# A recurrence cut into 63 chunks of 50 steps instead of 125 chunks of 25

## The chip, the cores and the metric

One core of one Trainium2 chip. The metric is the device time of one execution of the whole kernel in microseconds; the kernel before takes 4931.54 us (median of 3 runs, 4926.55 to 4933.31).

## The reference, cut to what matters

The program is a graph network with eight stages over 3125 nodes of 256 features. The change is in one of them, a recurrence that goes through the nodes in their order, with a state of two vectors of 256 numbers:

```
def step(carry, xs):                 # xi, xg, xo = rows of layernorm(x) @ U + b, one step for each node
    h, c = carry
    i = sigmoid(xi + h @ V_i)
    g = tanh(xg + h @ V_c)
    o = sigmoid(xo + h @ V_o)
    c_new = h * c + i * g            # the old h takes the place of a forget gate
    h_new = o * tanh(c_new)
    return (h_new, c_new), h_new
(_, _), hs = lax.scan(step, (0, 0), ...)    # 3125 steps, one after the other
x = x + hs
```

## The kernel before, in words

3125 steps in a row would leave the chip idle, so the kernel cuts the sequence into NC = 125 chunks of L = 25 steps and runs all chunks side by side, one column for each chunk. A **sweep** is L steps of all chunks. After a sweep each chunk's last state becomes the first state of the chunk to its right (`self.H`, `self.C`, with one column more), and the next sweep begins from it. A state forgets where it began, so after enough sweeps nothing changes any more. The kernel makes FREE = 9 sweeps without a look, compares the states that the last two sweeps handed on (lines 1885 to 1898), and makes more sweeps, one at a time, only if some number differs by more than TOL = 2^-18. In the profiled execution there are 225 steps, so nine sweeps and none more.

`gate_inputs` (from line 1902) computes everything that doesn't depend on the state: layer norm, transposes, the products with U, and adds the biases into `XG` [128, L, 6, NC]. Rows 0 to 5 of `XG` are i0, i1, o0, o1, g0, g1 (g is `c` in the weights' names; 0 and 1 are the halves of 128 of the 256 features). `recurrence_out` (line 1968) puts the results `HS` back into rows of nodes: ScalarE copies at line 1981, TensorE transposes at 1993, VectorE additions at 2002.

**One step of a sweep** (`Sweeps.run`) uses three engines, each with its own list of instructions written out by hand. Three semaphores order them: `gated` (TensorE has finished a bank), `acted` (ScalarE has finished something) and `stepped` (VectorE has).

- TensorE: six PSUM banks, in this order: g0, i0, g1, i1, o0, o1. Each bank already holds its gate's inputs, and two products (`product`, line 1807), one for each half of the old h, are added to it.
- ScalarE: a copy of the two output gates' inputs into banks 4 and 5 (1843), then g0, i0, g1, i1 (1833), tanh of c's half 0 (1838), o0, o1, tanh of c's half 1.
- VectorE: h*c (1874), then for half 0 i*g (1860) and c (1862), a copy of the next step's inputs into banks 0 and 1 (1856), the same two operations for half 1, h of half 0, h of half 1 (1866), and the copy of the next inputs into banks 2 and 3.

What frees TensorE for the next step is h of half 0: o0 times the tanh of c's half 0:

```
1865                e.wait_ge(acted, 9 * n + 7 + 2 * x)
1866                e.tensor_tensor(self.new_h(n)[:, x, :], Gt[:, 2 + x, :], t3[:, x, :],
```

Of the kernel before, what the change touches and what calls it, by code (L numbers as in the profile page):

```python
# [4 lines left out]
N, E, D = 3125, 50000, 256  # L5
# [1704 lines left out]
    k.over()  # L1710

L, NC = 25, 125
FREE = 9

def recurrence(k):

    nc = k.nc  # L1720
    with ExitStack() as ctx:
        XG = k.sb(ctx, [128, L, 6, NC])
        HS = k.sb(ctx, [128, L, 2, NC])
        V = k.sb(ctx, [128, 2, 6, 128])
        gate_inputs(k, XG, V)
        k.over()
        state = Sweeps(k, ctx, XG, HS, V)
        state.run(FREE, False)
        more = nc.values_load(state.go_on[0:1, 0:1], min_val=0, max_val=1)
        nc.all_engine_barrier(sem_only=True)  # L1730
        with nc.If(more == 1):
            with nc.Fori(0, 4):
                some = nc.values_load(state.go_on[0:1, 0:1], min_val=0, max_val=1)
                nc.all_engine_barrier(sem_only=True)
                with nc.If(some == 1):
                    with nc.Fori(0, (NC - FREE) // 4):
                        flag = nc.values_load(state.go_on[0:1, 0:1], min_val=0, max_val=1)
                        nc.all_engine_barrier(sem_only=True)
                        with nc.If(flag == 1):
                            state.run(1, True)  # L1740
        recurrence_out(k, HS)
    k.over()

class Sweeps:

# [30 lines left out]
    def run(self, sweeps, again):  # L1779
# [23 lines left out]
        with k.block() as block:  # L1803
            @block.tensor
            def _(e):
                def product(n, b, row, y):
                    return e.matmul(k.PS[:, b, 0:NC], V[:, y, row, :], self.old_h(n)[:, y, :], start=False,  # L1807
                                    stop=y == 1, skip_group_check=True)

                for n in range(steps):  # L1810
                    e.wait_ge(stepped, 9 * n if n > 0 else 1)
                    product(n, 0, 4, 0)
                    product(n, 1, 0, 0)
                    if n > 0:
                        e.wait_ge(stepped, 9 * n + 1)
                    product(n, 0, 4, 1).then_inc(gated, 1)
                    product(n, 1, 0, 1).then_inc(gated, 1)
                    e.wait_ge(stepped, 9 * n + 2)
                    for b, row in ((2, 5), (3, 1)):
                        product(n, b, row, 0)  # L1820
                        product(n, b, row, 1).then_inc(gated, 1)
                    e.wait_ge(acted, 9 * n + 1)
                    for b, row in ((4, 2), (5, 3)):
                        product(n, b, row, 0)
                        product(n, b, row, 1).then_inc(gated, 1)
                e.wait_ge(stepped, 9 * steps + 7)
                e.transpose(k.PS[0:1, 7, 0:128], df[:, 2:3], k.ident[:, :]).then_inc(gated, 1)

            @block.scalar
            def _(e):  # L1830
                def gate(n, b, row):
                    e.wait_ge(gated, 6 * n + b + 1)
                    e.activation(Gt[:, row, :], k.PS[:, b, 0:NC],  # L1833
                                 ACT.Tanh if row >= 4 else ACT.Sigmoid).then_inc(acted, 1)

                def state(n, x):
                    e.wait_ge(stepped, 9 * n + 5 + 3 * x)
                    e.activation(t3[:, x, :], self.new_c(n)[:, x, :], ACT.Tanh).then_inc(acted, 1)

                for n in range(steps):  # L1840
                    if n > 0:
                        e.wait_ge(acted, 9 * n - 1)
                    e.activation(k.PS[:, 4:6, 0:NC], XG[:, n % L, 4:6, :], ACT.Copy).then_inc(acted, 1)
                    gate(n, 0, 4)
                    gate(n, 1, 0)
                    gate(n, 2, 5)
                    gate(n, 3, 1)
                    state(n, 0)
                    gate(n, 4, 2)
                    gate(n, 5, 3)  # L1850
                    state(n, 1)

            @block.vector
            def _(e):
                def inputs(n, x):
                    e.tensor_copy(k.PS[:, 2 * x:2 * x + 2, 0:NC], XG[:, n % L, 2 * x:2 * x + 2, :]).then_inc(stepped, 1)

                def state(n, x):
                    e.wait_ge(acted, 9 * n + 3 + 2 * x)
                    e.tensor_tensor(t2[:, x, :], Gt[:, x, :], Gt[:, 4 + x, :], ALU.mult).then_inc(stepped, 1)  # L1860
                    e.wait_ge(stepped, 9 * n + 4 + 3 * x)
                    e.tensor_tensor(self.new_c(n)[:, x, :], t1[:, x, :], t2[:, x, :], ALU.add).then_inc(stepped, 1)

                def output(n, x):
                    e.wait_ge(acted, 9 * n + 7 + 2 * x)
                    e.tensor_tensor(self.new_h(n)[:, x, :], Gt[:, 2 + x, :], t3[:, x, :],  # L1866
                                    ALU.mult).then_inc(stepped, 1)

# [2 lines left out]
                for n in range(steps):  # L1871
                    if n > 0:
                        e.wait_ge(stepped, 9 * n + 1)
                    e.tensor_tensor(t1[:, :, :], self.old_h(n), self.old_c(n), ALU.mult).then_inc(stepped, 1)
                    state(n, 0)
                    inputs(n + 1, 0)
                    state(n, 1)
                    output(n, 0)
                    output(n, 1)
                    inputs(n + 1, 1)  # L1880
# [21 lines left out]
def gate_inputs(k, XG, V):  # L1902

    nc, a = k.nc, k.a
    with ExitStack() as c:
# [9 lines left out]

        def views(n):
            g, m6 = items[n]
            size = len(GROUPS[g]) * P
            return (XG[:, :, (1, 3, 4, 5, 0, 2)[m6], 20 * g:20 * g + size // L],
                    k.bank((6 + n) % 8, size).rearrange("p (c s) -> p s c", s=L), bg[:, m6:m6 + 1])  # L1920

        with k.block() as block:
            @block.sync
            def _(e):
                for n, g in enumerate("ioc"):
                    e.dma_start(U[:, :, 2 * n:2 * n + 2, :], a[f"L1_ffn_U_{g}"].rearrange(
                        "(k p) (m n) -> p k m n", p=128, m=2)).then_inc(*u_in.by(16))
                    e.dma_start(bg[:, 2 * n:2 * n + 2], a[f"L1_ffn_b_{g}"]).then_inc(*b_in.by(16))
                    e.dma_start(V[:, :, 2 * n:2 * n + 2, :], a[f"L1_ffn_V_{g}"].rearrange(
                        "(k p) (m n) -> p k m n", p=128, m=2)).then_inc(*v_in.by(16))  # L1930
                e.wait_ge(*v_in.at(48))
# [15 lines left out]
            @block.scalar  # L1947
            def _(e):
                norm.scalar(e)
                turned.scalar(e)  # L1950
                e.wait_ge(*b_in.at(48))
                for n in range(0, len(items), 2):
                    out, src, bias = views(n)
                    e.wait_ge(*full.at(n + 1))
                    e.activation(out, src, ACT.Identity, bias=bias).then_inc(*biased[0].by())

            @block.vector
            def _(e):
                norm.vector(e)
                turned.vector(e)  # L1960
                e.wait_ge(*b_in.at(48))
                for n in range(1, len(items), 2):
                    out, src, bias = views(n)
                    e.wait_ge(*full.at(n + 1))
                    e.tensor_scalar(out, src, bias, None, ALU.add).then_inc(*biased[1].by())

def recurrence_out(k, HS):
    nc = k.nc
    with ExitStack() as ctx:  # L1970
        rows = [k.sb(ctx, [128, 2, 2, 5, L]) for _ in range(3)]
        ordered, full, added = k.sig("ordered"), k.sig("order_full"), k.sig("order_added")
        with k.block() as block:
            @block.scalar
            def _(e):
                for i, ts in enumerate(PAIRS):
                    if i >= 3:
                        e.wait_ge(*full.at(i - 2))
                    for n, t in enumerate(ts):
                        for x in range(2):  # L1980
                            m = e.activation(rows[i % 3][:, n, x, :, :].rearrange("p c s -> p s c"),
                                             HS[:, :, x, 5 * t:5 * t + 5], ACT.Copy)
                    m.then_inc(*ordered.by())

            @block.tensor
            def _(e):
                for i, ts in enumerate(PAIRS):
# [3 lines left out]
                    for n, t in enumerate(ts):  # L1991
                        for x in range(2):
                            m = e.transpose(k.PS[0:P, i % 8, n * D + 128 * x:n * D + 128 * x + 128],
                                            rows[i % 3][:, n, x, :, :].rearrange("p c s -> p (c s)"), k.ident[:, :])
                    m.then_inc(*full.by())

            @block.vector
# [1005 lines left out]
```

## Time and profile before

| what | value |
|---|---|
| median of 3 runs | 4931.54 us |
| profiled execution, its own time | 4931.2 us |
| its span, first to last instruction | 4929.4 us |
| TensorE busy in the span | 3675.2 us (75%) |
| VectorE, ScalarE, GpSimd busy | 2854.0, 1612.7, 1370.8 us |
| mean granted TensorE clock | 0.848 of full speed |
| the sweeps, from their first to their last instruction | 2404 to 3168 us of the span |

The busy shares are means over stages with different limits. The change touches one stretch, the sweeps and a little before and after them, so that stretch has to be read by itself: what one step waits for, and how long it takes. Weight loads have an engine name of their own in the trace (PEld) and overlap with matmuls (PE). A matmul's duration includes the way of its results through the array, so that several stand at once; the distance from one start to the next tells the rate.

### The profile page before, as it was taken

What the parts mean: (1) busy time and instruction counts of PE and PEld (TensorE: products, weight loads), DVE (VectorE), ACT (ScalarE), POOL (GpSimd) and SP (SyncE); (2) the same over time, 40 slices, a digit from 0 to 9 for tenths busy, and PEclk for the clock granted to TensorE, in tenths of its full rate; (3) what the DMA queues carried; (4) which work ended last, traced back from release to release, by engine and by line L of the source; (5) the groups of instructions that cost most, each with busy time, mean ns of one, the idle gap of its engine ahead of it and who ended that gap; (6) DMA issues with size and microseconds to landing.
All of it is one profiled execution on the core that took longest, in us unless ns stands there. A gap on an engine that the chain in (4) does not pass through costs nothing. (4 is left out here: it accounts for less than half of the span.)

```text
span 4929.4 us, 65636 instructions
## 1 busy us (share of the span) xinstructions
PE 3675.2 (75%) x22326; PEld 3061.1 (62%) x22326; DVE 2854.0 (58%) x7818; ACT 1612.7 (33%) x4225; POOL 1370.8 (28%) x1316
## 2 busy tenths in 40 slices
PE   3666673863666660797999999799994899967696
PEld 2455553752555550676688888689994567757564
DVE  6788885554777746666477777742215333351544
ACT  1334341211434330563466666521100222220121
POOL 6777751717777710000000000000000222100242
PEclk8777775976777775898999999999996999979797
DMA  5454542234454528210000000043443111144113
GB/s 151 130 145 135 149 116 80 95 98 114 137 149 136 149 81 224 64 39 14 1 1 1 1 1 1 24 120 110 122 115 130 64 34 34 46 123 130 63 65 107
DMA packets 196899, 431.02 MB, mean 87 GB/s; under 512 B 59163, under 2 KB 124767, under 8 KB 196198
## 3 DMA queue, kind: packets, MB, share of 16 engines
q1 hardware_dynamic: 98026, 207.26, 14.9%
q0 software_dynamic: 72128, 180.10, 12.8%
q10 hardware_dynamic: 26418, 39.62, 2.6%
q8 instruction: 167, 2.74, 0.2%
q14 instruction: 160, 1.30, 0.1%
HBM read 343.24 MB, written 87.82 MB: 87 GB/s over the span
## 5 line engine op out<-in xcount | busy, mean ns | idle before, releaser
L787 POOL DMA_INDIRECT sb<-features,sb x850 | 905.7, 1065 | 262.1 <-issue 258.1
L1807 PE MATMUL ps<-sb 128*128 128x125 f32 x5400 | 690.2, 284 | 73.7 <-DVE sb L1866 72.9
L1807 PEld LDWEIGHTS ps<-sb 128*128 128x128 f32 x5400 | 638.0, 192 | 125.9 <-DVE sb L1866 115.0
L2092 PE MATMUL ps<-sb 125*125 125x256 f16 x5000 | 569.7, 275 | 15.8 <-DVE sb L2190 15.8
L2092 PEld LDWEIGHTS ps<-sb 125*125 125x125 f16 x5000 | 557.3, 138 | 21.0 <-issue 16.0
L135 POOL IOTA sb<- 128x56 f32 (+9 forms) x30 | 5.4, 216 | 1683.4 <-POOLq L1549 1623.4
L1833 ACT ACTIVATE sb<-ps 128x125 f32<-128x125 f32 x1350 | 360.7, 276 | 256.5 <-PE ps L1807 256.3
L2824 ACT ACTIVATE sb<-ps,sb 128x128 f32<-128x128 f32 x784 | 221.0, 376 | 604.1 <-PE ps L2749 604.1
L1051 PE MATMUL ps<-sb 128*125 128x260 f32 x1700 | 386.4, 386 | 38.4 <-PEq L1049 37.6
L1051 PEld LDWEIGHTS ps<-sb 128*125 128x125 f32 x1700 | 316.6, 189 | 107.8 <-issue 57.0
L2739 PE MATMUL ps<-sb 128*128 x896 | 374.3, 551 | 6.1 <-DVE sb L2797 1.7
L2761 PE MATMUL ps<-sb 128*128 x1568 | 365.9, 379 | 0.0
L1329 PE MATMUL ps<-sb 125*125 125x257 f32 x1250 | 280.9, 389 | 51.0 <-DVE sb L1308 51.0
L2761 PEld LDWEIGHTS ps<-sb 128*128 128x128 f32 x1568 | 285.0, 190 | 32.2 <-issue 0.3
L1329 PEld LDWEIGHTS ps<-sb 125*125 125x125 f32 x1250 | 240.6, 193 | 91.2 <-issue 29.5
L2712 POOL DMA_INDIRECT rows_y<-sb x168 | 165.9, 987 | 461.8 <-DVE sb L2804 456.6
L585 PE MATMUL ps<-sb 128*125 128x392 bf16 x850 | 257.3, 488 | 45.9 <-PEq L583 45.9
L2797 DVE COPY sb<-ps 128x256 f32<-128x256 f32 (+2 forms) x168 | 131.0, 780 | 202.9 <-PE ps L2739 201.6
L2707 POOL DMA_INDIRECT sb<-rows_x,sb x168 | 162.9, 970 | 307.0 <-POOLq L104 249.5
L585 PEld LDWEIGHTS ps<-sb 128*125 128x125 bf16 x850 | 172.4, 210 | 119.4 <-issue 54.2
L943 DVE TENSOR_TENSOR sb<-sb 128x1560 f32<-128x1560 f32 x150 | 244.9, 1687 | 1.7
L2804 DVE COPY sb<-ps 128x256 f32<-128x256 f32 x168 | 71.3, 424 | 294.1 <-PE ps L2761 294.1
(317 smaller groups left out, 5640.0 us busy)
## 6 DMA issues: line engine op xcount, KB each, us to landing
sb<-adj SPq DMA_DIRECT2D x112, 683.6 KB
neg<-sb SPq DMA_DIRECT2D x25, 683.6 KB
adj<-sb SPq DMA_DIRECT2D x25, 683.6 KB
sb<-neg SPq DMA_DIRECT2D x25, 683.6 KB
sb<-rows_y SPq DMA_DIRECT2D x30, 560.0 KB
sb<-in_L_ffn_W ACTq DMA_DIRECT2D x16, 1024.0 KB, 14.1
sb<-features,sb POOLq DMA_INDIRECT x850
sb<-adj ACTq DMA_DIRECT2D x13, 683.6 KB
```

The lines of the kernel that those rows point to most:

```text
L585: r = e.matmul(k.PS[0:P, 2 + x, 0:392], dt[:, w, :], self.hots[w % 4][:, 392 * x:392 * x + 392], start=w == 0, stop=w == W - 1)
L787: e.indirect_dma_start(hgs[i % 4][:, w, :], None, k.HR, indirect(ids[i % 3][:, w:w + 1])).then_inc(*hg_in[i % 4].by(16))
L943: e.tensor_tensor(v, v, al[:, w0:w1, :].unsqueeze(3).broadcast_to([128, w1 - w0, 4, 65]), ALU.mult).then_inc(scaled_token.sem, 1)
L1051: m = e.matmul(k.PS[0:P, 6, 0:260], wides[u % 2][:, w, :], hgs[u % 4][:, w, 0:260], start=w == 0, stop=w == W - 1)
L1329: m = e.matmul(k.PS[0:P, n, 0:257], work[u % 9][:, n * P:n * P + P], HA[:, j, 0:257], start=j == 0, stop=j == T - 1)
L1807: return e.matmul(k.PS[:, b, 0:NC], V[:, y, row, :], self.old_h(n)[:, y, :], start=False, stop=y == 1, skip_group_check=True)
L1833: e.activation(Gt[:, row, :], k.PS[:, b, 0:NC], ACT.Tanh if row >= 4 else ACT.Sigmoid).then_inc(acted, 1)
L2092: m = e.matmul(self.k.PS[0:P, v % 2, 0:D], self.ads[v % self.RING][:, j * P:j * P + P], part[:, j, :], start=j == 0 and x == 0, stop=j == ...
L2712: e.indirect_dma_start(k.YT, indirect(keep.target[:, n:n + 1]), ys[n % 4][:, :], None).then_inc(*y_stored[n % 4].by(16))
L2739: m = e.matmul(k.PS[:, up_bank(n) + c, 0:cols], xts[n % 2][:, x, :], w1f[:, bass.ds(v * (2 * hid) + (x * hid + c * 512), cols)], start=x = ...
L2761: m = e.matmul(k.PS[:, 5 + n % 2, 0:D], hts[n % 2][:, c, :], w2f[:, bass.ds(v * (nh * D) + c * D, D)], start=c == 0, stop=c == nh - 1)
L2824: m = e.activation(hts[n % 2][:, c, :], k.PS[:, turn_bank(n) + c // 4, (c % 4) * 128:(c % 4) * 128 + 128], ACT.Gelu, bias=cons[n % 4][:, c ...
```

## The change

Four things change.

1. L = 50, NC = 63, FREE = 5: five sweeps of 50 steps, 250 steps where there were 225. Every instruction of a step works on 63 columns instead of 125 (126 instead of 250 where it takes both halves). 62 chunks are whole; the last has 25 true steps, and a GpSimd memset fills the rest of its inputs with zeros.
2. ScalarE's order in a step: o0 and o1 now come ahead of the tanh of c's half 0. The copy of the next step's output gate inputs comes between the two tanh, where it was the first operation of a step.
3. VectorE's order: i*g of half 0, the copy of the next inputs into banks 0 and 1, then c of half 0, where the copy came behind c. The counts that the waits use follow. TensorE's wait for banks 4 and 5 points to the copy at its new place.
4. `gate_inputs` and `recurrence_out` handle pieces of 50 steps. The group of nodes that ends with half a chunk takes a second, short instruction; the ScalarE copies of `recurrence_out` take a pair of tiles at once (26 to 28 copies instead of 50).

```diff
-L, NC = 25, 125
-FREE = 9
+L, NC = 50, 63
+FREE = 5
...
-                    with nc.Fori(0, (NC - FREE) // 4):
+                    with nc.Fori(0, -(-(NC - FREE) // 4)):
...
@@ TensorE of a step
-                    e.wait_ge(acted, 9 * n + 1)
+                    e.wait_ge(acted, 9 * n if n > 0 else 1)
                     for b, row in ((4, 2), (5, 3)):
                         product(n, b, row, 0)
                         product(n, b, row, 1).then_inc(gated, 1)
@@ ScalarE of a step
                 def state(n, x):
-                    e.wait_ge(stepped, 9 * n + 5 + 3 * x)
+                    e.wait_ge(stepped, 9 * n + 6 + 2 * x)
                     e.activation(t3[:, x, :], self.new_c(n)[:, x, :], ACT.Tanh).then_inc(acted, 1)
 
+                def inputs(n):
+                    if n > 0:
+                        e.wait_ge(acted, 9 * n - 2)
+                    e.activation(k.PS[:, 4:6, 0:NC], XG[:, n % L, 4:6, :], ACT.Copy).then_inc(acted, 1)
+
+                inputs(0)
                 for n in range(steps):
-                    if n > 0:
-                        e.wait_ge(acted, 9 * n - 1)
-                    e.activation(k.PS[:, 4:6, 0:NC], XG[:, n % L, 4:6, :], ACT.Copy).then_inc(acted, 1)
                     gate(n, 0, 4)
                     gate(n, 1, 0)
                     gate(n, 2, 5)
                     gate(n, 3, 1)
-                    state(n, 0)
                     gate(n, 4, 2)
                     gate(n, 5, 3)
+                    state(n, 0)
+                    inputs(n + 1)
                     state(n, 1)
@@ VectorE of a step
-                def state(n, x):
+                def product(n, x):
                     e.wait_ge(acted, 9 * n + 3 + 2 * x)
                     e.tensor_tensor(t2[:, x, :], Gt[:, x, :], Gt[:, 4 + x, :], ALU.mult).then_inc(stepped, 1)
+
+                def state(n, x):
                     e.wait_ge(stepped, 9 * n + 4 + 3 * x)
                     e.tensor_tensor(self.new_c(n)[:, x, :], t1[:, x, :], t2[:, x, :], ALU.add).then_inc(stepped, 1)
 
                 def output(n, x):
-                    e.wait_ge(acted, 9 * n + 7 + 2 * x)
+                    e.wait_ge(acted, 9 * n + 8 + 2 * x)
...
                     e.tensor_tensor(t1[:, :, :], self.old_h(n), self.old_c(n), ALU.mult).then_inc(stepped, 1)
+                    product(n, 0)
+                    inputs(n + 1, 0)
                     state(n, 0)
-                    inputs(n + 1, 0)
+                    product(n, 1)
                     state(n, 1)
                     output(n, 0)
                     output(n, 1)
                     inputs(n + 1, 1)
@@ gate_inputs
+            @block.gpsimd
+            def _(e):
+                e.memset(XG[:, N - L * (NC - 1):L, :, NC - 1:NC], 0.0)
...
+                    for out, src in pieces:
+                        m = e.activation(out, src, ACT.Identity, bias=bias)
+                    m.then_inc(*biased[0].by())
@@ recurrence_out
-                    for n, t in enumerate(ts):
-                        for x in range(2):
-                            m = e.activation(rows[i % 3][:, n, x, :, :].rearrange("p c s -> p s c"),
-                                             HS[:, :, x, 5 * t:5 * t + 5], ACT.Copy)
+                    whole, rest = len(ts) * P // L, len(ts) * P % L
+                    for x in range(2):
+                        m = e.activation(rows[i % 3][:, x, 0:whole, :].rearrange("p c s -> p s c"),
+                                         HS[:, :, x, 5 * i:5 * i + whole], ACT.Copy)
```

## Rows read from the trace of the kernel before

**Rows 1.** The page of the profile: span, busy time, granted clock in 40 slices
```profile
span 4929.4 us, 65636 instructions
...
PE 3675.2 (75%) x22326; PEld 3061.1 (62%) x22326; DVE 2854.0 (58%) x7818; ACT 1612.7 (33%) x4225; POOL 1370.8 (28%) x1316
...
PEclk8777775976777775898999999999996999979797
```

**Rows 2.** The page's costliest groups, two of the recurrence: busy, mean ns, idle before
```profile
L1807 PE MATMUL ps<-sb 128*128 128x125 f32 x5400 | 690.2, 284 | 73.7 <-DVE sb L1866 72.9
...
L1833 ACT ACTIVATE sb<-ps 128x125 f32<-128x125 f32 x1350 | 360.7, 276 | 256.5 <-PE ps L1807 256.3
```

**Rows 3.** Windows: length, then busy us of PE, PEld, DVE, ACT, POOL, granted clock
```profile
2404.27:3168.15 763.88, 690.19 (x5400) 638.01 (x5400) 579.23 (x2026) 506.60 (x2026) 0.00 (x0) 1.00 0.00 1
```

**Rows 4.** Timeline of one step, 3005.48 to 3008.86: start, length, count, idle before
```profile
3005.48 3.06 PE L1807 MATMUL ps<-sb 128*128 128x125 f32 x24 [0.32 <-DVE sb L1866]
...
3008.13 0.28 ACT L1833 ACTIVATE sb<-ps 128x125 f32<-128x125 f32 x1
3008.32 0.29 DVE L1862 TENSOR_TENSOR sb<-sb 128x125 f32<-128x125 f32 x1
3008.52 0.28 DVE L1866 TENSOR_TENSOR sb<-sb 128x125 f32<-128x125 f32 x1
3008.58 0.28 ACT L1833 ACTIVATE sb<-ps 128x125 f32<-128x125 f32 x1 [0.17 <-PE ps L1807]
3008.75 0.30 ACT L1838 ACTIVATE sb<-sb 128x125 f32<-128x125 f32 x1
3008.86 2.87 PEld L1807 LDWEIGHTS ps<-sb 128*128 128x128 f32 x24 [0.51 <-DVE sb L1866]
```

**Rows 5.** Timeline of weight loads at a step's start (until 3005.70)
```profile
3005.48 0.41 PEld L1807 LDWEIGHTS ps<-sb 128*128 128x128 f32 x3 [0.51 <-DVE sb L1866]
```

**Rows 6.** Windows, TensorE alone, in a run of 8-column matmuls (line 263)
```profile
806.67:808.70 2.03, 2.03 (x19) 1.00 0.73 221
808.70:825.60 16.90, 16.90 (x83) 0.50 0.01 2
```

**Rows 7.** Groups of instructions, shapes apart: busy, mean ns, idle before
```profile
L1943 PE MATMUL ps<-sb 128*128 128x500 f32 x144 | 60.6, 582 | 0.1
...
L199 ACT ACTIVATE sb<-ps 128x500 f32<-128x500 f32 x42 | 24.7, 588 | 50.3 <-PE ps L187 50.3
L199 ACT ACTIVATE sb<-ps 128x125 f32<-128x125 f32 x7 | 1.9, 277 | 0.0
...
L1860 DVE TENSOR_TENSOR sb<-sb 128x125 f32<-128x125 f32 x450 | 130.8, 291 | 107.1 <-ACT sb L1833 107.1
...
L1874 DVE TENSOR_TENSOR sb<-sb 128x250 f32<-128x250 f32 x225 | 92.0, 409 | 0.0
```

**Rows 8.** Timeline of the sweeps' first two steps
```profile
2405.77 1.28 ACT L1833 ACT_TABLE_LOAD   x1
...
2409.08 4.57 PE L1807 MATMUL ps<-sb 128*128 128x125 f32 x24 [1.87 <-DVE sb L1866]
```

**Rows 9.** Windows around that pause, columns as in rows 3
```profile
2406.10:2409.50 3.40, 1.53 (x13) 1.34 (x13) 1.89 (x8) 2.77 (x9) 0.00 (x0) 1.00 0.00 0
2409.50:2412.90 3.40, 3.40 (x18) 3.40 (x17) 1.63 (x6) 1.22 (x5) 0.00 (x0) 0.50 0.00 0
```

**Rows 10.** Timeline of matmuls of the second step, while the clock is halved
```profile
2409.70 3.39 PE L1807 MATMUL ps<-sb 128*128 128x125 f32 x15
```

**Rows 11.** Line 1807 in 2409.65 to 2412.5: durations in ns, least, median, most
```profile
L1807 PE MATMUL ps<-sb x16: 292/417/422, 2409.4 to 2412.5; 128*128 128x125 f32 x16
```

**Rows 12.** Windows in the copying out and in an earlier stage, columns as in rows 3
```profile
3181.00:3190.90 9.90, 6.37 (x38) 4.65 (x37) 7.01 (x11) 7.99 (x33) 0.00 (x0) 1.00 0.00 0
1197.80:1204.60 6.80, 5.04 (x41) 4.01 (x42) 5.99 (x21) 4.47 (x7) 5.28 (x6) 0.50 0.45 117
```

**Rows 13.** Groups of instructions between 3168 and 3200: the copies of line 1981
```profile
L1981 ACT ACTIVATE sb<-sb 128x125 f32<-128x125 f32 x50 | 12.6, 466 | 8.5 <-issue 8.5
```

More of the change, by code:

```diff
@@ L1917, in views @@
             g, m6 = items[n]
-            size = len(GROUPS[g]) * P
-            return (XG[:, :, (1, 3, 4, 5, 0, 2)[m6], 20 * g:20 * g + size // L],
-                    k.bank((6 + n) % 8, size).rearrange("p (c s) -> p s c", s=L), bg[:, m6:m6 + 1])
+            size, row, c = len(GROUPS[g]) * P, (1, 3, 4, 5, 0, 2)[m6], 10 * g
+            whole = size // L
+            src = k.bank((6 + n) % 8, size)
+            out = [(XG[:, :, row, c:c + whole], src[:, 0:L * whole].rearrange("p (c s) -> p s c", s=L))]
+            if size % L:
+                out.append((XG[:, 0:size % L, row, c + whole:c + whole + 1],
+                            src[:, L * whole:size].rearrange("p (c s) -> p s c", c=1)))
+            return out, bg[:, m6:m6 + 1]
         with k.block() as block:
+            @block.gpsimd
+            def _(e):
+                e.memset(XG[:, N - L * (NC - 1):L, :, NC - 1:NC], 0.0)
             @block.sync
@@ L1952, in _ @@
                 for n in range(0, len(items), 2):
-                    out, src, bias = views(n)
+                    pieces, bias = views(n)
                     e.wait_ge(*full.at(n + 1))
-                    e.activation(out, src, ACT.Identity, bias=bias).then_inc(*biased[0].by())
+                    for out, src in pieces:
+                        m = e.activation(out, src, ACT.Identity, bias=bias)
+                    m.then_inc(*biased[0].by())
             @block.vector
@@ L1962, in _ @@
                 for n in range(1, len(items), 2):
-                    out, src, bias = views(n)
+                    pieces, bias = views(n)
                     e.wait_ge(*full.at(n + 1))
-                    e.tensor_scalar(out, src, bias, None, ALU.add).then_inc(*biased[1].by())
+                    for out, src in pieces:
+                        m = e.tensor_scalar(out, src, bias, None, ALU.add)
+                    m.then_inc(*biased[1].by())
 def recurrence_out(k, HS):
@@ L1970, in recurrence_out @@
     with ExitStack() as ctx:
-        rows = [k.sb(ctx, [128, 2, 2, 5, L]) for _ in range(3)]
+        rows = [k.sb(ctx, [128, 2, 5, L]) for _ in range(3)]
         ordered, full, added = k.sig("ordered"), k.sig("order_full"), k.sig("order_added")
@@ L1978, in _ @@
                         e.wait_ge(*full.at(i - 2))
-                    for n, t in enumerate(ts):
-                        for x in range(2):
-                            m = e.activation(rows[i % 3][:, n, x, :, :].rearrange("p c s -> p s c"),
-                                             HS[:, :, x, 5 * t:5 * t + 5], ACT.Copy)
+                    whole, rest = len(ts) * P // L, len(ts) * P % L
+                    for x in range(2):
+                        m = e.activation(rows[i % 3][:, x, 0:whole, :].rearrange("p c s -> p s c"),
+                                         HS[:, :, x, 5 * i:5 * i + whole], ACT.Copy)
+                        if rest:
+                            m = e.activation(rows[i % 3][:, x, whole:whole + 1, 0:rest].rearrange("p c s -> p s c"),
+                                             HS[:, 0:rest, x, NC - 1:NC], ACT.Copy)
                     m.then_inc(*ordered.by())
@@ L1993, in _ @@
                             m = e.transpose(k.PS[0:P, i % 8, n * D + 128 * x:n * D + 128 * x + 128],
-                                            rows[i % 3][:, n, x, :, :].rearrange("p c s -> p (c s)"), k.ident[:, :])
+                                            rows[i % 3][:, x, :, :].rearrange("p c s -> p (c s)")[:, n * P:n * P + P],
+                                            k.ident[:, :])
                     m.then_inc(*full.by())
```

## The prediction

> **What bounds it now.** I read the page first: TensorE is the busiest engine, its clock granted at 0.848 on average, with nines in the slices of the sweeps [rows 1], and the costliest group of all is the recurrence's products, 5400 matmuls, that is 225 steps of 24 [rows 2]. The window over the sweeps says 763.88 us at full clock, 1.00 or 2.4 GHz [rows 3]: 3.38 us a step. Everything the change touches lies in there or next to it. ScalarE spent 256.3 us waiting for TensorE there [rows 2], so the gates come as fast as the products allow.
>
> Then the timeline of one step [rows 4]. TensorE issues 24 pairs in a row, from 3005.48 to 3008.54, 0.11 us from pair to pair apart from a short stop for h's second half. The next step's first load starts at 3008.86. What it waited for is h of half 0 (3008.52 to 3008.80), which stood in VectorE's queue behind c of half 1 (3008.32) and needs o0 (3008.13 to 3008.41), not o1, whose gate runs only at 3008.58. So o0's gate and the products of o1 lie side by side: only 0.3 us of TensorE's time a step is lost.
>
> **What a pair costs with 63 columns.** This decides the case. A pair is a load of 128 columns of weights and a matmul of as many columns as there are chunks. The change halves the second and not the first. In the step's first three loads, which have no matmul in front of them to wait for, the distance is (0.41 - 0.19)/2 = 0.11 us [rows 5]. Nearer still is a run of matmuls with only 8 columns behind loads of 125: at full clock 19 of them take 2.03 us, 0.107 us each [rows 6]. So the load sets the pace and fewer columns buy nothing. The bounds: 0.109 us from these rows; from below 0.06, if only the columns counted. (500 columns take 582 ns and 125 take 284 ns [rows 2, 7], 0.8 ns a column, so 62 fewer save 0.05 of today's 0.11.) I take 0.109, since the 8-column run is a direct sight of it.
>
> The Trainium skill (TensorE: Matmul & The Clock Gate, "Back-to-back issue gap") gives an isolated matmul's gap as its columns over the clock plus 2.5 ns, which would halve the pair here; it adds that small matmuls pay for their loads, and the 0.107 us of [rows 6] sides with that.
>
> **What the clock does.** The 8-column run also shows the clock: after 2 us at 1.00 it was granted 0.50, that is 1.2 GHz, and stayed there for its 16.90 us, though matmuls followed each other without a pause [rows 6]. Loads alone don't hold the clock. The sweeps today hold it, but with one slip: the second step had to wait 1.87 us behind the table load of ScalarE's first sigmoid (1.28 us) [rows 8], the window after the pause is at 0.50, and then 1.00 is back [rows 9]. It came back after a stretch in which matmuls of 125 columns ran gapless at half clock, 0.40 us to 0.42 us long and 3.39 less 0.40 over 14, that is 0.214 us, apart [rows 10, 11]: columns filled nearly all of that time. The changed kernel has the same table load and pause. Once at half clock, its load alone takes those 0.214 us and its 63 columns half of them, so TensorE never runs as full as the stretch that brought the clock back. In an earlier stage matmuls with gaps, 5.04 busy of 6.80 us, stayed at 0.50 [rows 12]. On the other side, the transposes of the copying out, in groups with pauses, held 1.00 for 9.90 us [rows 12], once they had it. So I expect the clock to fall in the first two steps and stay down for all five sweeps.
>
> The Trainium skill (the same page, "What's actually happening") says the low clock follows idleness and activity releases it; read plainly, an engine that never goes idle keeps 2.4 GHz. The 8-column run did not go idle and lost it, so the trace here contradicts that reading; by it the second rival below would be the outcome.
>
> **The step, term by term, at half clock.** ScalarE's new order puts o1 ahead of the tanh of c's half 0, and h of half 0 needs that tanh. So o1's four products and its gate, today beside the path, come onto it: 4 x 0.21 = 0.85 us at half clock. The chain from one h of half 0 to the next:
> - its end to the first load: 0.05 [rows 4];
> - 24 pairs at 0.2136: 5.13. The second half of h comes some 0.35 us after the first (two short ScalarE operations), while the first four pairs take 0.85, so today's stop goes away;
> - the last matmul: 0.42 [rows 11] less 62 columns at twice 0.8 ns, 0.32;
> - to ScalarE: 0.04 (3008.54 to 3008.58); o1 to the tanh behind it: 0.17 [rows 4] less 0.05, 0.12;
> - the tanh: 0.30 less 0.05, 0.25. (500 elements 588 ns, 125 elements 277 ns [rows 7]: 0.83 ns each.);
> - to VectorE: 0.04, taken as the last hand-over; h itself: 0.28 less 0.05, 0.23. (250 elements 409 ns, 125 elements 291 ns [rows 7]: 0.94 ns each.)
>
> Sum 6.18 us. 250 steps are 1545 us, less 1.4 us because the first step still runs at full clock, against 763.9 us [rows 3]: +779.7 us.
>
> **The rest.** The copy of the output gates' inputs now stands between the two tanh. It delays h of half 1 by some 0.15 us, covered by the first four pairs; without that cover it would cost those 0.15 us a step. TensorE's wait for it is met long before bank 4 comes up. On VectorE, i*g, the copy and c of half 0 all run while TensorE is at later banks, and c of half 1 is done before o1, so VectorE's queue no longer delays h of half 0: cost nothing, cover 1 us and more. The last copy of next inputs has eight pairs of cover. The memset is on an idle GpSimd. Six short instructions more in the bias additions stand beside TensorE's products: 0 to 0.5 us. In the copying out, 50 ScalarE copies took 12.6 us [rows 13]; 26 to 28 longer ones at about 0.35 us save 3 us, but the transposes behind them (0.85 us a pair of tiles at half clock) take one back: -2 us. No DMA is added or moved.
>
> **The number of sweeps** stays as planned. The boundary at node 50j has 200 steps behind it after four sweeps, exactly what it had after eight of the old ones, and the fifth adds 50 where the ninth added 25. Where the old comparison found nothing above TOL, the new one should find nothing either, as it compares the same states with ones still nearer to the limit.
>
> **Sum.** 4931.2 + 779.7 - 2 = 5708.9, taken as 5708 us. The profiled execution is 0.3 us below the median, so nothing is to be corrected.
>
> **Rivals.**
> 1. *Faster: the pair shrinks with the columns.* Where load and matmul really share the work by columns, a pair takes 0.06 us. Then TensorE is fast, the second products wait for h's second half until 0.41 us, and the step is 0.41 + 20 x 0.06 + 0.91 (the tail above with a matmul of 0.23) = 2.52 us: 630 + 1.4 - 763.9 - 2, so 4797 us. It decides below (763.9/250 - 0.96)/24 = 0.087 us a pair. For it: no row has a matmul of about 63 columns behind a full load, so the price is not seen itself. Against it: [rows 5, 6]. Chance 0.05.
> 2. *Full clock all through.* The pair is 0.109 us, the step 0.05 + 2.62 + 0.23 + 0.04 + 0.12 + 0.25 + 0.04 + 0.23 = 3.58 us; 895 + 1.4 - 763.9 - 2 gives 5061 us. The price against today: 25 steps more and o1 on the path. For it: the transposes of [rows 12] and that matmuls with 63 columns lie between the 8 that lost the clock and the 125 that held it. Against it: the pause at the start, from which no gapless work of full matmuls leads back. Chance 0.10.
> 3. *One sweep more,* if some state still differs by more than TOL: 50 x 6.18 us and some 10 us around it, 6027 us. Chance 0.02.
> 4. *No difference,* by effects that cancel: chance 0.01.
>
> The forecast has 0.82. Its own uncertainty is 0.3 us a step, five small terms of 0.02 us each and the pace of the loads at half clock, plus a share of time at full clock that I can't exclude: 5610 to 5800 us, which holds nearly all of its 0.82. A measurement of this kernel can tell about 0.2% from no change, some 10 us. Slower by more than that: forecast, rivals 2 and 3, 0.94. Faster: rival 1, 0.05. Same: 0.01.
>
> **What the new profile would show.** The sweeps' window at a granted clock of 0.50 but for its first microseconds, 6000 loads in it, loads 0.213 us apart, and an idle time of about 1 us ahead of each step's first load, released by h of half 0. The tanh of c's half 0 right behind o1's gate. Loads 0.109 us apart and a step of 3.6 us would leave rival 2; 0.06 us and a step of 2.5 us rival 1. Wrong in another way it would be if TensorE's first load waited for one of the copies of next inputs, or if the clock changed back and forth within the sweeps: then the time lies between 5061 and 5708 us.

## The result, and the profile after

The changed kernel takes 5685.97 us (median of 8 runs, 5681.75 to 5693.86) against 4930.42 us in as many runs of the kernel before: a ratio of 1.1536, 95% interval 1.1524 to 1.1549. The prediction was 5708 us, with a range of 5610 to 5800.

The page of the changed kernel, span, busy times and granted clock in 40 slices, to be read beside [rows 1] (the last line is the granted clock, in tenths of full speed):

```profile
span 5688.4 us, 67272 instructions
...
PE 4323.6 (76%) x22926; PEld 3715.4 (65%) x22926; DVE 2734.4 (48%) x8046; ACT 1565.3 (28%) x4432; POOL 1371.9 (24%) x1317
...
PEclk7777769667777599855555555555999889979698
```

The slices of the sweeps, nines before, are fives now: TensorE at 1.2 GHz. The windows over all the sweeps, over their first two stretches, and over the rest (columns as in [rows 3]; the last two numbers of each are the busy share of the DMA engines and GB/s):

```profile
2405.35:3928.50 1523.15, 1344.13 (x6000) 1297.34 (x6000) 460.46 (x2250) 458.95 (x2252) 0.00 (x0) 0.50 0.00 1
...
2404.00:2407.40 3.40, 2.76 (x25) 2.62 (x24) 0.67 (x3) 2.31 (x4) 0.00 (x0) 1.00 0.02 5
2407.40:2410.80 3.40, 2.68 (x14) 2.50 (x13) 1.75 (x9) 2.04 (x9) 0.00 (x0) 0.50 0.00 0
2410.80:3930.00 1519.20, 1339.45 (x5973) 1292.85 (x5972) 459.67 (x2245) 455.02 (x2241) 0.00 (x0) 0.50 0.00 1
```

The sweeps take 1523.15 us where they took 763.88 [rows 3], 759.3 us more, and the span grew by 759.0 us: everything is in them. (The sweeps begin 1.1 us later, and the stretch after them, to the end of the span, is 1.4 us shorter.) 250 steps give 6.09 us a step. The clock fell at about 2407.4, in the first step, earlier than before [rows 9], and it did not come back: the last window is at 0.50 throughout.

The groups of the sweeps in the changed kernel (busy, mean ns, idle before), answering to [rows 2, 7]:

```profile
L1808 PE MATMUL ps<-sb 128*128 128x63 f32 x6000 | 1344.1, 423 | 179.0 <-DVE sb L1873 178.3 <-DVE ps L1861 0.6
L1808 PEld LDWEIGHTS ps<-sb 128*128 128x128 f32 x6000 | 1297.3, 331 | 225.7 <-DVE sb L1873 224.9 <-DVE ps L1861 0.8
L1834 ACT ACTIVATE sb<-ps 128x63 f32<-128x63 f32 x1500 | 335.2, 224 | 1064.2 <-PE ps L1808 1064.2
...
L1873 DVE TENSOR_TENSOR sb<-sb 128x63 f32<-128x63 f32 x500 | 112.7, 225 | 368.4 <-ACT sb L1839 339.3
```

The short operations did become shorter with the columns, ScalarE's gates from 276 to 224 ns and h from 286 to 225 ns. ScalarE waits four times as long for TensorE, 1064 us. And the loads now stand still 0.90 us a step (225.7 us over 250 steps) for h of half 0, line 1873. The timeline between two steps (columns as in [rows 4]) shows why:

```profile
3006.82 0.22 ACT L1834 ACTIVATE sb<-ps 128x63 f32<-128x63 f32 x1 [0.63 <-PE ps L1808]
3006.94 0.25 ACT L1839 ACTIVATE sb<-sb 128x63 f32<-128x63 f32 x1
3007.09 0.27 ACT L1844 ACTIVATE ps<-sb 128x126 f32<-128x126 f32 x1
3007.22 0.57 DVE L1873 TENSOR_TENSOR sb<-sb 128x63 f32<-128x63 f32 x2 [1.36 <-ACT sb L1839]
3007.29 0.24 ACT L1839 ACTIVATE sb<-sb 128x63 f32<-128x63 f32 x1
3007.50 4.98 PEld L1808 LDWEIGHTS ps<-sb 128*128 128x128 f32 x23 [0.90 <-DVE sb L1873]
```

o1's gate, the last of the six, starts at 3006.82; the tanh of c's half 0 follows 0.12 us behind it, h of half 0 begins at 3007.22, the first load at 3007.50. Nothing of this chain ran beside a product. In [rows 4] h of half 0 began while o1 was still in TensorE.

How the sweeps begin, in the timeline of the kernel before (one line, its first step) and in that of the changed kernel:

```profile
2404.27 2.94 PE L1807 MATMUL ps<-sb 128*128 128x125 f32 x24 [0.77 <-DVE ps L1856]
```
```profile
2405.41 3.58 PE L1808 MATMUL ps<-sb 128*128 128x63 f32 x24 [0.64 <-DVE ps L1861]
...
2406.87 1.28 ACT L1834 ACT_TABLE_LOAD   x1
...
2409.70 5.38 PE L1808 MATMUL ps<-sb 128*128 128x63 f32 x24 [0.72 <-DVE sb L1873]
```

The first step has its 24 pairs in 3.58 us, partly at each clock; the second and every later one needs 5.38 us for them. The pause between them is 0.72 us, not the 1.87 us of [rows 8]. Of the 1.15 us less, 0.64 are the first step's pairs, which became longer (3.58 us against 2.94), and the rest is that the second step starts 4.29 us after the first instead of 4.81. 0.72 us is also what TensorE's matmuls stand still before every later step (179.0 us over 250), so in this kernel the table load makes no pause of its own, and the clock had fallen 1.6 us before this pause began.

### The profile page after: what moved, and what is told of

Same layout as the page of the kernel before. It is cut to its first block and busy times, and to the rows that moved or that the text cites. A ratio compares the mean times of both kernels' runs of the same rounds, so it can differ in the third digit from the quotient of the medians.

```text
span 5688.4 us, 67272 instructions
## 1 busy us (share of the span) xinstructions
PE 4323.6 (76%) x22926; PEld 3715.4 (65%) x22926; DVE 2734.4 (48%) x8046; ACT 1565.3 (28%) x4432; POOL 1371.9 (24%) x1317
## 5 line engine op out<-in xcount | busy, mean ns | idle before, releaser
L1808 PE MATMUL ps<-sb 128*128 128x63 f32 x6000 | 1344.1, 423 | 179.0 <-DVE sb L1873 178.3
L1808 PEld LDWEIGHTS ps<-sb 128*128 128x128 f32 x6000 | 1297.3, 331 | 225.7 <-DVE sb L1873 224.9
L1834 ACT ACTIVATE sb<-ps 128x63 f32<-128x63 f32 x1500 | 335.2, 224 | 1064.2 <-PE ps L1808 1064.2
L1865 DVE TENSOR_TENSOR sb<-sb 128x63 f32<-128x63 f32 x500 | 112.8, 226 | 685.9 <-ACT sb L1834 685.9
L2787 PEld LDWEIGHTS ps<-sb 128*128 128x128 f32 x1568 | 285.0, 190 | 32.2 <-issue 0.3
L1873 DVE TENSOR_TENSOR sb<-sb 128x63 f32<-128x63 f32 x500 | 112.7, 225 | 368.4 <-ACT sb L1839 339.3
L2765 PEld LDWEIGHTS ps<-sb 128*128 128x128 f32 x896 | 160.0, 194 | 129.1 <-issue 125.7
```

The lines of the kernel that those rows point to most:

```text
L1834: e.activation(Gt[:, row, :], k.PS[:, b, 0:NC], ACT.Tanh if row >= 4 else ACT.Sigmoid).then_inc(acted, 1)
L2765: m = e.matmul(k.PS[:, up_bank(n) + c, 0:cols], xts[n % 2][:, x, :], w1f[:, bass.ds(v * (2 * hid) + (x * hid + c * 512), cols)], start=x = ...
L2787: m = e.matmul(k.PS[:, 5 + n % 2, 0:D], hts[n % 2][:, c, :], w2f[:, bass.ds(v * (nh * D) + c * D, D)], start=c == 0, stop=c == nh - 1)
```

## The experiments

Two theories of the clock and three parts of the cost were to be told apart. Theory A is the prediction's: loads of full weights set the pace, and narrow matmuls behind them can't hold or regain the clock. Theory B puts it down to the new order's pauses, rival C to the pause at the start alone.

### e1_old_order_63: 63 chunks, the order of the kernel before

```diff
@@ ScalarE of a step
+                    state(n, 0)
                     gate(n, 4, 2)
                     gate(n, 5, 3)
-                    state(n, 0)
-                    inputs(n + 1)
                     state(n, 1)
@@ VectorE of a step
-                    product(n, 0)
-                    inputs(n + 1, 0)
                     state(n, 0)
-                    product(n, 1)
+                    inputs(n + 1, 0)
                     state(n, 1)
```

The copy of the output gates' inputs is the first operation of a step again, `state` holds both of VectorE's operations, and the counts of the waits are those of the kernel before.

> 63 chunks of 50 steps, but ScalarE's and VectorE's order of the kernel before. Theory A (narrow matmuls behind full weight loads can't bring the clock back once it has fallen; the load sets the pace of a pair): granted clock 0.50 in the sweeps, pairs 0.2136 us apart, o1's four products beside the chain again, so a step of 24 x 0.2136 = 5.13 us and up to 0.1 us of waiting for h's second half, 5.2 us; 250 steps are 1300 us instead of 1523, the kernel about 5465 us. Theory B (the clock stays low because the new order makes TensorE pause about 0.9 us in each step): the pause is gone, so the clock comes back to 1.00, a step takes about 2.9 us, the kernel about 4890 us.

5474.72 us, ratio 1.1105 (1.1087 to 1.1124). The window over its sweeps, and the group of its products:

```profile
2398.20:3711.50 1313.30, 1310.42 (x6001) 1297.27 (x6001) 486.99 (x2258) 451.02 (x2251) 0.00 (x0) 0.50 0.00 1
```
```profile
L1807 PE MATMUL ps<-sb 128*128 128x63 f32 x6000 | 1310.1, 423 | 1.3 <-DVE sb L1866 0.6 <-DVE ps L1856 0.6
```

TensorE's matmuls are idle for 1.3 us out of 1313 by their records, and the clock is still at 0.50. Theory B falls. The order costs 1523.15 - 1313.30 = 210 us at this clock, 0.84 us a step. That is as much as four pairs at 0.213, but not for that reason alone: here TensorE itself sets the step, 24 pairs (5.13 us) and a stop of 0.12 us for h of half 1, which is 5.25. The changed kernel's step is the same 24 pairs and 0.97 us that come behind them, 6.10, and 0.97 less 0.12 is 0.85.

### e2_new_order_125: 125 chunks, the changed kernel's order

```diff
@@ ScalarE of a step
-                    state(n, 0)
                     gate(n, 4, 2)
                     gate(n, 5, 3)
+                    state(n, 0)
+                    inputs(n + 1)
                     state(n, 1)
```

VectorE's order and the counts of the waits are the changed kernel's too; L, NC and FREE stay at 25, 125 and 9.

> 125 chunks of 25 steps with the changed kernel's order. Theory A: matmuls of 125 columns hold or regain the clock, 1.00 in the sweeps but for one slip; o1 on the chain makes the step 2.67 (last matmul's start) + 0.31 + 0.17 + 0.30 + 0.03 + 0.29 + 0.05 = 3.8 us instead of 3.38, 225 steps 860 us, the kernel about 5025 us. Theory B: TensorE's pause of about 1 us a step takes the clock down also here, wholly or by turns, the granted clock is clearly below 1.00 and the kernel at 5200 us or more.

5040.86 us, ratio 1.0227 (1.0210 to 1.0244). Its sweeps, and one step of TensorE:

```profile
2401.30:3274.50 873.20, 672.48 (x5400) 630.19 (x5400) 589.10 (x2027) 518.57 (x2028) 0.00 (x0) 1.00 0.00 1
```
```profile
3002.71 2.99 PE L1808 MATMUL ps<-sb 128*128 128x125 f32 x24 [0.89 <-DVE sb L1873]
```

Full clock with a pause of 0.89 us in every step, longer than the changed kernel's 0.72. So pauses of this length don't take the clock from matmuls of 125 columns. A step is 3.88 us, and the order alone costs 109 us.

### e3_wide: the changed kernel with matmuls of 126 columns

```diff
-                    return e.matmul(k.PS[:, b, 0:NC], V[:, y, row, :], self.old_h(n)[:, y, :], start=False,
+                    return e.matmul(k.PS[:, b, 0:2 * NC].rearrange("p (r c) -> p r c", r=2), V[:, y, row, :],
+                                    self.old_h(n)[:, y, :].unsqueeze(1).broadcast_to([128, 2, NC]), start=False,
```

The six matmuls of the block ahead of the sweeps are widened in the same way.

> The changed kernel, but each matmul reads its 63 columns of h twice, 126 columns, into an unused part of the bank; everything else on 63. TensorE has twice the columns to work through. Theory A: at half clock these matmuls run without a gap behind the loads, the clock comes back to 1.00 after the first steps and stays; pairs 0.112 us apart, a step 2.67 + 0.31 + 0.12 + 0.25 + 0.03 + 0.23 + 0.05 = 3.66 us, 250 steps 915 us, the kernel about 5080 us, 600 us less than the changed kernel though it computes more. Theory B: the pauses are the same, so the clock stays at 0.50 and the kernel is at 5685 us or above.

5078.80 us, ratio 1.0298 (1.0281 to 1.0315):

```profile
2401.80:3317.50 915.70, 735.90 (x6000) 688.63 (x6000) 460.42 (x2252) 459.57 (x2253) 0.00 (x0) 1.00 0.00 1
```

Each matmul reads its columns twice, for nothing, and the kernel is 607 us faster. Only the width of the matmuls differs from the changed kernel, so those 607 us are the price of the clock. The step is 3.66 us. The expectation had the clock fall and come back; it was at 1.00 from the first step on, so this run shows that the wide matmuls keep the clock and not that they regain it. That matmuls of 125 columns regain it is in [rows 9] and again in e9 below.

### e4_tables: no table load in the first step

```diff
+            @block.scalar
+            def _(e):
+                e.activation(Gt[0:1, 0, 0:1], k.epsc[0:1, 0:1], ACT.Sigmoid)
```

> The changed kernel with one tiny sigmoid on ScalarE in the block ahead of the sweeps, so that no table is loaded inside the first step and TensorE isn't held up there. Theory A in its strong form (63 columns behind full loads, with TensorE idle for a quarter of the step, don't hold the clock even without the slip): the clock falls within the first steps all the same, step 6.1 us, the kernel about 5685 us. Rival C (only the pause at the start took the clock away): 1.00 all through, loads 0.109 us apart, step 3.55 us, the kernel about 5050 us.

5684.92 us, ratio 1.1528 (1.1509 to 1.1547). The beginning of its sweeps in the timeline, and the window over them:

```profile
2399.99 1.28 ACT L1796 ACT_TABLE_LOAD   x1 [0.69 <-PEq L104]
...
2402.20 3.67 PE L1812 MATMUL ps<-sb 128*128 128x63 f32 x24 [0.65 <-DVE ps L1865]
...
2406.58 5.38 PE L1812 MATMUL ps<-sb 128*128 128x63 f32 x24 [0.71 <-DVE sb L1877]
```
```profile
2402.20:3925.70 1523.50, 1344.40 (x6000) 1297.61 (x6000) 460.63 (x2251) 456.41 (x2250) 0.00 (x0) 0.50 0.00 1
```

The table is loaded ahead, the first step isn't held up, and the clock falls within it all the same. The pause that the prediction blamed isn't needed. But there are other pauses between the blocks just ahead of it, so the next two runs put the narrow steps into the middle of a running sweep.

### e7_warm_then_narrow and e8_warm_old_order: 25 wide steps, then narrow ones

Both start from the edit of e3 and put a branch into it. e8 has besides the order of the kernel before, as in e1.

```diff
+                    if n >= 25:
+                        return e.matmul(k.PS[:, b, 0:NC], V[:, y, row, :], self.old_h(n)[:, y, :], start=False,
+                                        stop=y == 1, skip_group_check=True)
                     return e.matmul(k.PS[:, b, 0:2 * NC].rearrange("p (r c) -> p r c", r=2), V[:, y, row, :],
```

> The changed kernel whose first 25 steps have 126 columns and the other 225 have 63, without any pause between: the sweeps reach their narrow steps at full clock. Theory A (the narrow matmuls with the new order's pauses can't hold it): 25 x 3.7 and 225 x 6.1 us, the kernel about 5625 us, the clock falls right after step 25 and doesn't come back. Rival C (they hold it once they have it, only the start is bad): 3.6 us a step to the end, loads 0.109 us apart, about 5065 us.

> As e7, with the engines' order of the kernel before, so that TensorE hardly pauses in a step. If narrow matmuls lose the clock for being narrow behind full loads: 25 x 3.2 and 225 x 5.25 us, the kernel about 5425 us. If it is narrowness and pauses together, this one holds 1.00: a step of 3.17 us with loads 0.109 us apart, the kernel about 4960 us. I hold the second for a little likelier.

e7: 5627.79 us, ratio 1.1408 (1.1386 to 1.1431). e8: 5421.02 us, ratio 1.0989 (1.0967 to 1.1011). e7's windows from the first narrow step on, and its weight loads in the last wide step (2491.07) and the first three narrow ones:

```profile
2494.70:2500.10 5.40, 4.65 (x40) 4.52 (x40) 2.83 (x15) 2.51 (x13) 0.00 (x0) 1.00 0.01 3
2500.10:3865.00 1364.90, 1202.75 (x5364) 1160.47 (x5362) 414.05 (x2021) 408.31 (x2014) 0.00 (x0) 0.50 0.00 1
```
```profile
2491.07 2.75 PEld L1811 LDWEIGHTS ps<-sb 128*128 128x128 f32 x24 [0.91 <-DVE sb L1877]
2494.73 2.75 PEld L1809 LDWEIGHTS ps<-sb 128*128 128x128 f32 x24 [0.90 <-DVE sb L1877]
2498.34 3.58 PEld L1809 LDWEIGHTS ps<-sb 128*128 128x128 f32 x24 [0.85 <-DVE sb L1877]
2502.81 5.19 PEld L1809 LDWEIGHTS ps<-sb 128*128 128x128 f32 x24 [0.90 <-DVE sb L1877]
```

The same for e8, the windows and the loads of its last wide and its first two narrow steps:

```profile
2489.67:2502.40 12.73, 12.22 (x97) 11.40 (x97) 7.62 (x36) 7.26 (x38) 0.00 (x0) 1.00 0.01 1
2502.40:3664.00 1161.60, 1159.46 (x5305) 1147.90 (x5305) 431.51 (x1997) 396.98 (x1991) 0.00 (x0) 0.50 0.00 1
```
```profile
2486.47 2.89 PEld L1810 LDWEIGHTS ps<-sb 128*128 128x128 f32 x24 [0.32 <-DVE sb L1870]
2489.67 2.90 PEld L1808 LDWEIGHTS ps<-sb 128*128 128x128 f32 x24 [0.32 <-DVE sb L1870]
2492.84 2.90 PEld L1808 LDWEIGHTS ps<-sb 128*128 128x128 f32 x24 [0.26 <-DVE sb L1870]
```

Two things are to be seen. The clock goes from 1.00 to 0.50 in running sweeps, 5.4 us after the matmuls became narrow in e7 and 12.7 us after in e8, and does not return. Rival C falls. So does my leaning in e8: without the new order's pauses, narrow matmuls lose the clock too. They kept it a few steps longer there, but with one trace of each run it is not shown that the order is why. And these few steps at full clock give the price that no row of before had: the 24 loads of the last 126-column step take 2.75 us, those of the first 63-column step 2.75 us, from 2494.73 to 2498.34 is a step of 3.61 us, which was rival 2's 3.58. Halving the columns saves nothing on a pair, both have 0.11 us; the step is 0.05 us shorter than the wide one (2491.07 to 2494.73) by what comes behind the last load.

### e5_wide_old_order: both losses undone

The edits of e1 and e3 together.

> 63 chunks of 50 steps with matmuls of 126 columns (63 read twice) and the engines' order of the kernel before: both suspected losses undone, only the number of steps is left. Theory A: clock 1.00, o1 beside the chain, a step 3.22 us (today's 3.38 less about 0.05 for each of the three or four short operations of ScalarE and VectorE on the chain), 250 steps 806 us against 764 of the kernel before, the kernel about 4972 us. If the order counted only at half clock, it would be at e3_wide's 5079 us.

4974.11 us, ratio 1.0086 (1.0070 to 1.0103):

```profile
2407.60:3213.00 805.40, 771.61 (x6000) 707.21 (x6000) 476.53 (x2253) 451.12 (x2251) 0.00 (x0) 1.00 0.01 1
```

The best that 63 chunks gave, and still 0.9% slower than the kernel before: a step of 3.22 us, 0.16 us shorter than before, but 25 steps more.

### e9_eight_sweeps: the kernel before with one sweep less

```diff
-FREE = 9
+FREE = 8
```

> The kernel before with FREE = 8: one sweep of 25 steps less. If the states of the seventh and the eighth sweep agree within TOL, it saves 25 x 3.38 = 84.5 us, the kernel about 4848 us, and the term of the 25 steps is measured by itself. If they don't, a ninth sweep follows at the price of a comparison and a restart of the block, about 10 to 15 us more than before: 4943 us.

5075.14 us, ratio 1.0293 (1.0276 to 1.0310), neither of the two numbers expected: two sweeps followed, not one. The windows over its eight sweeps and over the two:

```profile
2404.80:3080.30 675.50, 610.45 (x4776) 564.48 (x4776) 512.32 (x1791) 448.04 (x1791) 0.00 (x0) 1.00 0.00 1
3095.00:3179.60 84.60, 76.97 (x588) 71.36 (x589) 62.58 (x218) 54.30 (x218) 0.00 (x0) 0.97 0.01 1
3190.60:3275.50 84.90, 77.24 (x591) 71.63 (x592) 62.79 (x219) 54.43 (x219) 0.00 (x0) 0.97 0.00 0
```

A sweep of 25 steps is 84.6 us and one more costs 95.6 us from start to start (3095.0 to 3190.6). Each of the two begins at 0.50, behind the stop for the comparison (its first 2 us or more), and gets back to 1.00, which makes its window's mean 0.97. Two came because an extra sweep starts from `H[1]`, which after an even number of free sweeps is the older state (this is read from the code, not shown by itself): the first of them repeated the eighth. What it does show is that the states after 175 and after 200 steps still differ by more than TOL, where those after 200 and 225 don't. Four sweeps of 50 would compare the states after 150 and 200, and by this they should not be enough; no run tried it.

### e10_copy_first and e11_copy_tables: can the kernel before be beaten?

```diff
                     e.tensor_tensor(t1[:, :, :], self.old_h(n), self.old_c(n), ALU.mult).then_inc(stepped, 1)
+                    e.wait_ge(acted, 9 * n + 3)
+                    inputs(n + 1, 0)
                     state(n, 0)
-                    inputs(n + 1, 0)
                     state(n, 1)
```

e11 has the tiny sigmoid of e4 besides.

> The kernel before (125 chunks of 25), VectorE's copy of the next inputs into banks 0 and 1 moved from between c of half 0 and i*g of half 1 to right behind h*c, where it waits for i0's gate. Walked through the rows of one step of before, c of half 1 and with it h of half 0 then come 0.05 us earlier: a step of 3.33 us instead of 3.38, 225 steps 11 us less, the kernel about 4921 us, a ratio of 0.9978. If VectorE's queue isn't what holds h of half 0 at 125 columns, nothing changes; if the copy, waiting for i0's gate, delays i*g of half 0, it is up to 0.3 us a step slower, about 5000 us.

> The same with the sigmoid's table loaded in the block ahead of the sweeps. The 1.28 us table load in the first step and the stretch at half clock behind it (the second step took 4.8 us instead of 3.38) go away: 3 us less than e10, about 4918 us, a ratio of 0.9972. If the clock falls at the start all the same, only the pause of 1.3 us is saved.

e10: 4932.30 us, ratio 1.0001 (0.9992 to 1.0010). e11: 4929.17 us, ratio 0.9993 (0.9984 to 1.0002). Neither can be told from the kernel before. A step of e10, from ScalarE's tanh on:

```profile
3004.19 0.31 ACT L1838 ACTIVATE sb<-sb 128x125 f32<-128x125 f32 x1
3004.40 0.57 ACT L1833 ACTIVATE sb<-ps 128x125 f32<-128x125 f32 x2
3004.44 0.29 DVE L1862 TENSOR_TENSOR sb<-sb 128x125 f32<-128x125 f32 x1
3004.69 0.29 DVE L1866 TENSOR_TENSOR sb<-sb 128x125 f32<-128x125 f32 x1
3005.04 2.15 PEld L1807 LDWEIGHTS ps<-sb 128*128 128x128 f32 x18 [0.56 <-DVE sb L1866]
```

The step is still 3.39 us (its loads start at 3001.65 and 3005.04). VectorE no longer holds h of half 0, since c of half 1 starts earlier, 2.79 us after the first load instead of 2.84. But the copy pushed c of half 0 back (2.22 us after the first load instead of 1.95), with it the tanh, and o0's gate, which stands behind the tanh on ScalarE, now starts 2.75 us after the first load instead of 2.65. The expectation had walked through VectorE's queue and not through ScalarE's. In e11's trace the slip at the start is gone (the second step's matmuls start 3.32 us after the first's, in e10 4.90), but the 3 us between the two medians are inside the interval. No version with a shorter time than the kernel before was found.

## Why the prediction was right

**The clock (most of the time lost).** The forecast was that it falls in the first two steps and stays at 0.50. It fell in the first. Its share is 607 us of the 759 (e3_wide against the changed kernel). The reason in the prediction had two parts. That matmuls of 63 columns don't bring the clock back was right: they didn't in 1519 us of this kernel. That the table load's pause takes it away was wrong, and it was luck that the outcome did not hang on it. That pause does not exist in the changed kernel (0.72 us, as before any step), and the clock was down before it. e4 has no table load there, e7 no pause that the wide steps did not have, and both lose the clock. The narrow matmuls lose it by themselves, so rival 2 fell for a reason that the prediction did not have. Why the width decides is open; these runs show only that it does, with loads, order and pauses as they were.

The Trainium skill (TensorE: Matmul & The Clock Gate, "What's actually happening") ties the low clock to idleness. Read as the prediction read it, that an engine which never goes idle keeps 2.4 GHz, this does not hold here: e1's TensorE has idle records for 1.3 of 1313 us and a granted clock of 0.50, and the 8-column run goes the same way [rows 6].

**The pace of a pair.** Predicted 0.2136 us at half clock, 24 of them 5.13 us. Measured: the 24 matmuls of a step take 5.38 us from first start to last end, where the chain of the prediction had 5.13 + 0.32 = 5.45. The last matmul's record is not shorter with 63 columns (0.42, not 0.32), but only 23 distances lie ahead of it, not 24: 23 x 0.2136 + 0.42 is 5.33, and the first pair takes 0.05 more. The mis-sized terms partly cancel, by luck, and leave 0.07 us. At full clock the 0.109 was 0.11 (e7).

**o1 on the chain.** Predicted 0.85 us a step at half clock, measured 0.84 (e1), where part of the match is chance, as said there. At full clock it is 110 us over 250 steps (e3 less e5) or 109 us over 225 (e2).

**The small terms.** 0.12, 0.25, 0.04 and 0.23 us in the tail were 0.12, 0.25, 0.03 and 0.23. The step is 6.10 us (98 of them from 2409.70 to 3007.50) where 6.18 was said. Over 250 steps that is 20 us, the distance of the sweeps from their forecast (1523.2 against 1545 less 1.4). The other 2 us between 5708 and 5686 are no more than executions differ by.

**The rest.** The comparison after the fifth sweep let the kernel go on at once, with 250 steps. TensorE waits for a copy of next inputs at the very start of the sweeps (0.6 us) and nowhere else. The copying out and all behind it is 1.4 us shorter, where 2 us were said, but not by the sum that was made: the pairwise copies took some 0.47 us each, 25 of them in 11.68 us, and not 0.35, so ScalarE's copies as a whole save next to nothing. Where the 1.4 us come from is open.

**The parts, from the sweeps' windows:** 763.9 us before; 805.4 with 63 chunks, old order and wide matmuls (25 steps more, shorter small operations, +41.5); 915.7 with the new order (+110.3); 1523.2 with narrow matmuls (+607.5).

## What to carry to other kernels

A matmul that loads new weights each time cost at least the load here: with 8, 63 and 126 columns a pair took about 0.11 us at full clock, so cutting the columns in half saved nothing and only added steps. Before narrowing matmuls, look whether the clock survives: it stayed at half with TensorE's records idle for 1.3 of 1313 us, and reading the same columns twice gave 607 us back. When an order of operations on one engine is changed, follow what the next step's first instruction needs, and see which operation that used to run beside the matmuls now comes after the last one.

## What was not expected of the hardware

- Narrow matmuls lose the clock even without pauses and even after a start at full clock: 63 columns behind 128-column float32 loads, 12.7 us in e8, then 0.50 for 1161.60 us with TensorE busy 1159.46 of them.
- At half clock the records give a matmul of 63 columns 421 to 423 ns, and one of 125 columns 417 ns [rows 11]: the duration of a record doesn't show the columns. The distance between starts, 0.2136 us with both widths, shows what sets the pace.
